# Two-corner rows in the gather table, no stored sums, and the norm's root by Newton steps on VectorE

**Profile.** How to read it: one execution, slowest core, us unless ns; L and a number is a source line. 1 busy time by engine, 2 the same in 40 slices (tenths; PEclk the granted TensorE clock), 3 DMA queues, 4 the chain that set the end, 5 groups by cost and what they waited for, 6 DMA issues and landing times. The chain is left out here.

```text
span 2962.6 us, 46488 instructions
## 1 busy us (share of the span) xinstructions
PE 2513.7 (85%) x14126; PEld 2137.4 (72%) x14126; DVE 1975.5 (67%) x5541; ACT 1801.4 (61%) x4192; POOL 1952.4 (66%) x1734
## 2 busy tenths in 40 slices
PE   7889778886799889978997899879987999699493
PEld 4555566765699779967986788669875998488483
DVE  4655578995678568856885688658865777565202
ACT  4545445553577567756774677557755776287393
POOL 2000377878766777777777777877787877763614
PEclk9989899998999999989998999899999999799697
DMA  8998899996899899989997999889988998796545
GB/s 268 293 313 267 257 393 404 395 364 224 334 362 333 265 345 391 374 275 339 386 382 262 334 367 391 277 312 382 376 294 303 360 384 321 268 369 210 172 155 153
DMA packets 427911, 937.13 MB, mean 316 GB/s; under 512 B 54024, under 2 KB 232712, under 8 KB 427408
## 3 DMA queue, kind: packets, MB, share of 16 engines
q0 software_dynamic: 190464, 671.20, 61.5%
q1 hardware_dynamic: 235296, 260.86, 26.6%
q10 hardware_dynamic: 1904, 2.11, 0.2%
HBM read 741.23 MB, written 192.76 MB: 315 GB/s over the span
## 5 line engine op out<-in xcount | busy, mean ns | idle before, releaser
L721 DVE SCALAR_TENSOR_TENSOR arena<-arena,plan_st 128x256 f32<-128x256 f32 x3456 | 1411.6, 479 | 480.1 <-ACT arena L447 476.7
L382 POOL DMA_INDIRECT arena<-corner_table,plan_st x1152 | 1301.9, 1130 | 430.9 <-issue 264.8
L778 PE MATMUL psum<-wc_sb,bt 128*128 128x256 f32 x4608 | 1189.4, 404 | 227.4 <-ACT bt L452 224.0
L778 PEld LDWEIGHTS psum<-wc_sb,bt 128*128 128x128 f32 x4608 | 892.4, 202 | 380.4 <-ACT bt L452 265.7
L447 ACT ACTIVATE arena<-arena,plan_st 128x256 f32<-128x256 f32 x1152 | 552.2, 505 | 645.8 <-DMA arena<-corner_table,plan_st 634.4
L408 POOL DMA_INDIRECT yg<-ysort,pos x256 | 280.0, 1094 | 201.9 <-issue 144.5
L854 PE MATMUL psum<-ident,arena 128*128 128x128 f32 x2304 | 361.6, 281 | 24.7 <-DVE arena L721 24.6
L854 PEld LDWEIGHTS psum<-ident,arena 128*128 128x128 f32 x2304 | 301.8, 147 | 93.1 <-issue 20.8
L452 ACT ACTIVATE bt<-psum 128x512 f32<-128x512 f32 x576 | 334.5, 581 | 34.5 <-PE psum L854 33.7
L396 POOL DMA_INDIRECT usort<-arena,pos x256 | 290.6, 1135 | 78.7 <-issue 77.4
L834 PE MATMUL psum<-xt,wcur 128*128 128x128 f32 x2624 | 327.1, 279 | 11.3 <-ACT hid L469 11.3
(11 more groups left out here) (99 smaller groups left out, 1842.3 us busy)
## 6 DMA issues: line engine op xcount, KB each, us to landing
corner_table<-arena SPq DMA_DIRECT2D x256, 256.0 KB, 4.4
xin<-usort SPq DMA_DIRECT2D x164, 256.0 KB, 6.7
ysort<-y SPq DMA_DIRECT2D x164, 256.0 KB, 6.0
arena<-in_x SPq DMA_DIRECT2D x64, 512.0 KB, 6.4
arena<-corner_table,plan_st POOLq DMA_INDIRECT x1152, 7.2
sums<-both SPq DMA_DIRECT2D x32, 512.0 KB, 7.5
acc<-sums SPq DMA_DIRECT2D x128, 128.0 KB, 5.8
out<-acc SPq DMA_DIRECT2D x128, 128.0 KB, 5.0
```

Source lines behind the costliest of these rows:

```text
L382: pool.indirect_dma_start(ring[v % RING], None, table, bass.IndirectOffsetOnAxis(ap=plan_st[:, v // HU, CORNERS, v % HU:v % HU + 1].bitcas ...
L721: dve.scalar_tensor_tensor(out=dst, in0=ring[v % RING][:, q * C:(q + 1) * C], scalar=plan_st[:, v // HU, q, v % HU:v % HU + 1], in1=dst, o ...
L778: ins = pe.matmul(psum[:, h, t * C:(t + 1) * C], bt[:, q % 2, n:n + P], wc_sb[:, w:w + C], start=False, stop=k9 == TAPS - 1 and k == KC - ...
```

**Starting point.**

| what | value |
|---|---|
| median of 3 runs (lowest to highest) | 2967.64 us (2960.43 to 2969.45) |
| the profiled execution's own time; its span | 2964.4 us; 2962.6 us |
| mean granted TensorE clock | 0.935 |
| busy: TensorE, VectorE, ScalarE, GpSimd | 85%, 67%, 61%, 66% of the span |
| memory read, written | 741.23 MB, 192.76 MB |
| transfers: gathers by software queue; the rest | 671.20 MB; 260.86 MB |
| first gather of GpSimd (its timeline) | 346.03 us |
| table writes; stores and loads of `sums` | 256 of 256 KB; 32 of 512 KB and 128 of 128 KB |
| TensorE for one expert tile, 400 to 2640 us (lines 834, 822, 819, 844: 246.0 + 252.4 + 105.3 + 76.0 us over some 125 tiles) | 5.4 us |

**Task.**

```python
# x: (4, 64, 64, 256) f32; 3x3 deformable convolution, then a mixture of 8 experts, top 2
x = x + deform_conv(_ln_c(x))        # offsets and mask from a plain 3x3 convolution
#   every output pixel and tap: 4 bilinear corners of the padded image, weighted, times kernel
t = tokens(x)                        # 16384 tokens of 256
n = _ln_t(t)                         # (t - mean) / sqrt(var + 1e-5)
out = n + sum over the 2 chosen experts of weight * (gelu(n @ w1[e] + b1[e]) @ w2[e] + b2[e])
x = t + out                          # both the token and its norm are added
```

**Modification.**

- A table row holds two corners (the two image rows of one column position); a gather reads two neighbouring rows, 4 x 256 floats, as one piece. The corner order in the plan is transposed to match.
- The ring of gathered tiles falls from 12 to 8. The super-block buffers rise from 7 to 12 and live until the combination.
- `sums` is gone: ScalarE makes token plus norm from the kept normalized token, mean and 1 + deviation, one slot before each combination.
- In the main stage VectorE makes the reciprocal root by a shift, a subtraction and four Newton steps of three operations; GpSimd's power is gone there. Norm, router and sort stand 7 slots sooner in the slot numbers, the scatters five (nine for the last group).
- The last two groups are of 2 + 2 super-blocks instead of 3 + 1, and the spacing of tiles and combinations differs. The zero fills of the sort buffers are issued in the first stage.

```diff
-PAD = H + 1
+PAD, WIDE = H + 1, W + 2
...
-RING = 12
-USES = UNITS // RING
+RING = 8
...
-GROUPS = ((0, 4), (4, 8), (8, 12), (12, 16), (16, 20), (20, 24), (24, 28), (28, 31), (31, 32))
-STEPS = (3.55, 3.55, 3.55, 3.55, 3.55, 3.0, 1.7, 1.0, 1.0)
-COMB_STEPS = (4, 4, 4, 4, 4, 3, 2, 1, 1)
+GROUPS = ((0, 4), (4, 8), (8, 12), (12, 16), (16, 20), (20, 24), (24, 28), (28, 30), (30, 32))
+STEPS = (3.55, 3.55, 3.55, 3.55, 3.55, 3.55, 1.4, 2.0, 1.0)
+COMB_STEPS = (3, 3, 3, 3, 3, 2, 1, 1, 1)
+SCATTERS = (24, 24, 24, 24, 24, 24, 24, 24, 20)
+SCATTER_STEPS = (1, 1, 1, 1, 1, 1, 1, 1, 0.5)
...
-UR = 7
+UR, KEPT = 12, 16
...
-X_LOAD, SUM0, SUM1, POW, PRE, BOTH, NORM, TURN, LOGIT, TOP = -9, -3, 4, 10, 9, 10, 12, 13, 17, 18
-HOT, COUNT, TW, STARTS, PLACE, POS, SCATTER = 19, 20, 20, 21, 22, 23, 29
+X_LOAD, SUM0, SUM1, NORM, TURN, LOGIT, TOP = -9, -3, 4, 5, 6, 10, 11
+HOT, COUNT, TW, STARTS, PLACE, POS = 12, 13, 13, 14, 15, 16
...
+NEWTON = 4
+ROOT = 2 + 3 * NEWTON
...
-        x = max(x + 1, group_slot(g) + tokens(g) + SCATTER + 1)
+        scatter_slot += [group_slot(g) + SCATTERS[g] + int(n * SCATTER_STEPS[g]) for n in range(tokens(g))]
+        x = max(x + 1, scatter_slot[-1] + 4)
...
-    table = nc.dram_tensor("corner_table", [BATCH * PAD * PAD, CORNERS * C], fp32, kind="Internal").ap()
+    table = nc.dram_tensor("corner_table", [BATCH * PAD * WIDE, 2 * C], fp32, kind="Internal").ap()
...
+                for j in (2 * i - 8, 2 * i - 7):
+                    if 0 <= j < len(fills):
+                        if j == 0:
+                            sp.wait_ge(s_row, 4)
+                        sp.dma_start(fills[j].rearrange("(p a) c -> p (a c)", a=2), xin[:, NXIN - 1, :]).then_inc(s_fill, 16)
...
-                    for q in range(CORNERS):
+                    for a in range(2):
...
+                            y0 = 2 * BT * jj + half + 1 - a
+                            dst = table_v[bb, y0:y0 + 2 * BT - 1:2, 1:1 + W, a, :].rearrange("t x c -> x t c")
                             sp.dma_start(dst, xb[r][half * W:(half + 1) * W, :, :]).then_inc(a_tab[r], 16)
...
+                    sp.wait_ge(acc_set, BT * (s - UR + 1))
                 sp.dma_start(u[s % UR], x_blocks[s]).then_inc(x_res[s % 2], 16)
...
-                if (s := super_at(slot, NORM)) is not None:
-                    sp.wait_ge(s_done, BT * (s + 1))
-                    sp.dma_start(sums[s], both[:].rearrange("p t c -> p (t c)")).then_inc(s_out, 16)
...
-                if (n := COMB_AT.get(slot + 2)) is not None:
-                    at(sp, out_done[n % NACC], 16 * (n // NACC))
-                    sp.wait_ge(s_out, 16 * (n // BT + 1))
-                    sp.dma_start(acc[:, n % NACC, :], sums[n // BT][:, n % BT * C:(n % BT + 1) * C]).then_inc(s_in[n % NACC], 16)
...
-                if (s := super_at(slot, POW)) is not None:
-                    pool.wait_ge(eps_done, s + 1)
-                    pool.tensor_tensor(out=rstd[:], in0=veps[:], in1=mhalf[:], op=ALU.pow).then_inc(rstd_done, 1)
...
-                            ring[v % RING], None, table,
+                            ring[r], None, table,
+                            bass.IndirectOffsetOnAxis(ap=plan_st[:, v // HU, CORNERS, v % HU:v % HU + 1].bitcast(i32), axis=0)).then_inc(g_ready[r], 16)
...
-                if (s := super_at(slot, BOTH)) is not None:
-                    act.wait_ge(pre, 2 * (s + 1))
-                    at(act, s_out, 16 * s)
-                    for t in range(BT):
-                        act.activation(both[:, t, :], u[s % UR][:, t, :], ACT.Identity, bias=nb[:, t:t + 1], scale=rs1[:, t:t + 1]).then_inc(s_done, 1)
+                if (n := COMB_AT.get(slot + 1)) is not None:
+                    s, t = divmod(n, BT)
+                    act.wait_ge(kept, 2 * (s + 1))
+                    at(act, out_done[n % NACC], 16 * (n // NACC))
+                    act.activation(acc[:, n % NACC, :], u[s % UR][:, t, :], ACT.Identity, bias=mean[:, s % KEPT, t:t + 1],
+                                   scale=std1[:, s % KEPT, t:t + 1]).then_inc(acc_set, 1)
...
+            def root(s):
+                k = [ROOT * s]
+                def link(ins):
+                    k[0] += 1
+                    ins.then_inc(rstd_done, 1)
+                    dve.wait_ge(rstd_done, k[0])
+                dve.wait_ge(eps_done, s + 1)
+                link(dve.tensor_scalar(half_bits[:], veps[:].bitcast(i32), 1, None, ALU.logical_shift_right))
+                link(dve.tensor_scalar(rstd[:].bitcast(i32), half_bits[:], -1.0, float(0x5f3759df), ALU.mult, ALU.add))
+                for _ in range(NEWTON):
+                    link(dve.tensor_tensor(slope[:], rstd[:], rstd[:], ALU.mult))
+                    link(dve.scalar_tensor_tensor(out=slope[:], in0=slope[:], scalar=-0.5, in1=veps[:], op0=ALU.mult, op1=ALU.mult))
+                    link(dve.scalar_tensor_tensor(out=rstd[:], in0=slope[:], scalar=1.5, in1=rstd[:], op0=ALU.add, op1=ALU.mult))
+                assert k[0] == ROOT * (s + 1)
...
-                    dve.wait_ge(s_in[n % NACC], 16 * (n // NACC + 1))
+                    dve.wait_ge(acc_set, n + 1)
...
-                if (s := super_at(slot, PRE)) is not None:
-                    dve.wait_ge(rstd_done, s + 1)
-                    dve.tensor_scalar(rs1[:], rstd[:], 1.0, None, ALU.add).then_inc(pre, 1)
-                    dve.scalar_tensor_tensor(out=nb[:], in0=mv[:, :, 0], scalar=-1.0, in1=rstd[:], op0=ALU.mult, op1=ALU.mult).then_inc(pre, 1)
                 if (s := super_at(slot, NORM)) is not None:
-                    dve.wait_ge(s_done, BT * (s + 1))
+                    root(s)
+                    dve.tensor_copy(mean[:, s % KEPT, :], mv[:, :, 0]).then_inc(kept, 1)
+                    dve.tensor_tensor(std[:], veps[:], rstd[:], ALU.mult).then_inc(s_std, 1)
                     for t in range(BT):
                         dve.tensor_scalar(u[s % UR][:, t, :], u[s % UR][:, t, :], mv[:, t, 0:1], rstd[:, t:t + 1],
                                           ALU.subtract, ALU.mult).then_inc(u_done, 1)
+                    dve.wait_ge(s_std, s + 1)
+                    dve.tensor_scalar(std1[:, s % KEPT, :], std[:], 1.0, None, ALU.add).then_inc(kept, 1)
```

More of the change, by code:

```diff
@@ L65, in schedule @@
 def schedule():
-    tile_slot, comb_slot, x, c = [], [], -1.0, -1
+    scatter_slot, tile_slot, comb_slot, x, c = [], [], [], -1.0, -1
     for g in range(len(GROUPS)):
-        x = max(x + 1, group_slot(g) + tokens(g) + SCATTER + 1)
+        scatter_slot += [group_slot(g) + SCATTERS[g] + int(n * SCATTER_STEPS[g]) for n in range(tokens(g))]
+        x = max(x + 1, scatter_slot[-1] + 4)
         for j in range(tiles(g)):
-            if j:
-                x += STEPS[g] if x < SLOTS else 1
+            x += STEPS[g] if j else 0
             tile_slot.append(int(x))
@@ L75, in schedule @@
         for n in range(tokens(g)):
-            if n:
-                c += COMB_STEPS[g] if c < SLOTS else 1
+            c += COMB_STEPS[g] if n else 0
             comb_slot.append(c)
-    return tile_slot, comb_slot
-TILE_SLOT, COMB_SLOT = schedule()
+    return scatter_slot, tile_slot, comb_slot
+SCATTER_SLOT, TILE_SLOT, COMB_SLOT = schedule()
 TILE_AT = {x: i for i, x in enumerate(TILE_SLOT)}
 COMB_AT = {c: n for n, c in enumerate(COMB_SLOT)}
+SCATTER_AT = {c: [n for n, d in enumerate(SCATTER_SLOT) if d == c] for c in SCATTER_SLOT}
 FIRST_TILE = [sum(tiles(h) for h in range(g)) for g in range(len(GROUPS) + 1)]
@@ L123, in metaformer_kernel @@
     AX = mybir.AxisListType
-    table = nc.dram_tensor("corner_table", [BATCH * PAD * PAD, CORNERS * C], fp32, kind="Internal").ap()
+    table = nc.dram_tensor("corner_table", [BATCH * PAD * WIDE, 2 * C], fp32, kind="Internal").ap()
     plans = nc.dram_tensor("plans", [SUPERS, P, 2 * PLAN], fp32, kind="Internal").ap()
-    sums = nc.dram_tensor("sums", [SUPERS, P, BT * C], fp32, kind="Internal").ap()
     sort_tiles = [max(tiles(g) for g in range(len(GROUPS)) if SORT_IN[g] == n) for n in range(2)]
@@ L131, in metaformer_kernel @@
     ysort = [nc.dram_tensor(f"ysort{n}", [tiles(n) * TILE, C], fp32, kind="Internal").ap() for n in range(NG)]
-    table_v = table.rearrange("(b y x) (q c) -> b y x q c", y=PAD, x=PAD, q=CORNERS)
+    table_v = table.rearrange("(b y x) (a c) -> b y x a c", y=PAD, x=WIDE, a=2)
     x_blocks = x.rearrange("b (n r) w c -> (b n) (r w) c", r=2 * BT).rearrange("n (t p) c -> n p t c", p=P)
@@ L155, in metaformer_kernel @@
         ut = sb("ut", [P, KC, BT * P])
-        both = sb("both", [P, BT, C])
         xin, xt, hid, y = sb("xin", [P, NXIN, 2 * C]), sb("xt", [P, 2, 2 * C]), sb("hid", [P, 2, 2 * C]), sb("y", [P, 2, 2 * C])
@@ L161, in metaformer_kernel @@
         veps, rstd, mhalf = sb("veps", [P, BT]), sb("rstd", [P, BT]), sb("mhalf", [P, BT])
-        rs1, nb = sb("rs1", [P, BT]), sb("nb", [P, BT])
+        std, slope, half_bits = sb("std", [P, BT]), sb("slope", [P, BT]), sb("half_bits", [P, BT], i32)
```

(69 more changed lines are left out.)

**Estimate beforehand.** No single engine was taken as the limit: DMA and TensorE near full in the offset stage, alternating in the main stage beside a busy GpSimd. Offset 20, main stage net 15 and tail 45 us gained make 80: 2885 us, range 2800 to 2965.

**Effect.** Change in run time: +4.8%.

The changed kernel took 3105.48 us (median of 4 runs, 3093.1 to 3108.0) against 2968.1 us for the kernel before: ratio 1.0475, 95% interval 1.0447 to 1.0502. The profiled execution took 3107.66 us with a span of 3105.9 us.

A forecast was written before the change was run, and what follows sets the result against it.

The forecast's parts named there:

- The ring of 8 lets gathers lead by 4 slots instead of 6: 10 us lost: Main stage: the smaller ring of gathered tiles shortens the gathers' lead from 6 slots to 4, costing 10 us.
- mostly in idle time: 15 us: Main stage: VectorE's 14 dependent small operations per super-block take near 3 us, 90 us in all, but cost only 15 us.
- The prediction's way to the other side: Main stage: gather landings and VectorE's root stop add 0.35 us on 576 slots, 200 us; about 3100 us; slower given 0.12.
- The offset stage, 20 us off: Stage up to about 346 us: table written in half the bytes, sort-buffer fills added; TensorE allows about a tenth, 20 us gained.
- The power taken from GpSimd, 35 us off: Main stage: 30 powers of 1161 ns leave GpSimd, which paces much of the stage; some 35 us gained.
- The stored sums and the fills, 5 us of queueing: Main stage: 33.5 MB of sums written and read back go, saving 5 us of DMA queueing; fills move into the offset stage.
- The tail, 45 us off: After the last sort: 12 tiles follow instead of 24, saving 65 us, of which some 20 return; 45 us gained.

**Why the prediction was wrong.**

The prediction was 2885 us, some 80 us faster; the kernel took 3105.48 us, 137 us slower.

**Main cause.** In the main stage a gather that GpSimd starts while VectorE runs multiply-adds without a gap waits for the end of the run, and the change made that costly in two ways that feed each other: the ring of gathered tiles cut from 12 to 8, and the norm moved right behind the residual's statistics. VectorE is then held for 6.4 us, the ring fills, and VectorE works it off in a run of up to 24; a gather that starts in it lasts until it ends (7.67 us instead of 0.94), and with only four slots of lead VectorE then idles some 7 us. One wait added on VectorE at each slot, which breaks the run and leaves ring, norm and root as changed, took the kernel from 3105.48 to 2945.31 us, ratio 0.9943 to the kernel before; gathers of over 3 us went from 36 to none. A ring of 12 put back (the experts' weight blocks overlap there to make room) gave 2985.82 us, norm, router and sort three slots later gave 2995.41 us, both together 2941.29 us. In that last kernel gathers of over 2 us still lose 172.1 us in all, so it is the blocking together with the short lead and the long hold that costs, not the blocking alone.

**The failed step: "The ring of 8 lets gathers lead by 4 slots instead of 6: 10 us lost".** The shorter lead was priced as if nothing held VectorE for long, and the router's earlier place was given no price at all; only the root was, "mostly in idle time: 15 us". On the kernel before the ring of 8 alone cost 89 us. With the early norm, the root and the rest of the change the main stage lost 164 us besides the 45 us by which its last super-block grew. The prediction's way to the other side, that with four slots of lead each gather's landing and the stop for the root show in the slot time, 0.35 us a slot and about 3100 us, came near in number: 2548.0 us over 576 slots is 4.42 us a slot against 4.06. Its mechanism was only in part the one measured, and the closeness is partly luck: the lead was too short, but some 0.08 us of the 0.36 belong to the longer last super-block, and it was the issue of gathers that came late, not their landing, whose median from issue was 6.3 us against 7.2 before. With the gap at each slot, and the same ring of 8, the main stage took 2383.3 us, 4.14 us a slot. Slower was given 0.12. The profile of before could have raised it: the gathers' mean of 1130 ns stood well above their median of 957 ns, and single ones lasted up to 10.0 us, so GpSimd was already being blocked, and a shorter lead covers less of that.

**The offset stage, 20 us off: nothing came.** Its end moved from 346.0 to 346.4 us, although the DMA share from 74 to 148 us fell from 0.95 to 0.72. A high share was taken for a bound; TensorE's 65.64 us there didn't move. Which engine sets that stage's pace was not tested.

**The power taken from GpSimd, 35 us off: not seen.** With the power put back and the norm three slots later the kernel took 2982.74 us, with the Newton root in the same late place 2995.41 us. The exchange gained nothing there and cost some 13 us. The prediction had 35 us gained and 15 us lost by it. The root's length was right: 14 small operations on VectorE in 3.0 us.

**The stored sums and the fills, 5 us of queueing:** no run isolates them. The bytes fell by 68 MB in all. With the gap at each slot the main stage still took 2383.3 us against 2338.8, about as much more as its last super-block grew by, so a gain of theirs doesn't show; whether the short ring takes one away again is open.

**The tail, 45 us off: right in kind, too large in size.** The prediction had 12 expert tiles follow the last sort instead of 24, 65 us less, of which 20 us return. Counted from the last gather, 29 tiles follow instead of 34; that stretch shrank by 66 us, and 45 us came back in the last super-block with its denser tiles and its scatters: some 21 us net. Up to 11.5 us of this may be only the ring's later issue, for with a ring of 8 alone the stretch shrank by as much. With the gap at each slot, 44.5 us more of main stage and 66 us less of tail make 22 us, near that kernel's lead of 18 us over the kernel before.

**What to carry to other kernels.**

Price a buffer's lead together with the longest hold of the engine that frees it, from the timeline around that hold and not from mean durations. When an engine that issues indirect transfers shows single issues several times their usual length, look for a gapless run of two-input operations on VectorE beside it; a wait at the boundary of each piece of work cost little here and let the issues through. And a DMA share near one does not show that a stage waits for its bytes: here the share fell from 0.95 to 0.72 and the stage took as long as before.

**What the runs showed of the hardware.**

GpSimd's gathers were held up for far longer than one instruction of VectorE. A multiply-add with two inputs in the on-chip buffer (SBUF) takes 478 ns, yet a gather that started in a run lasted until the run's end: 7.67 us in a run of 24, 12.42 us in a run of 36. With a wait for the last operation at each slot's boundary, VectorE's run behind the norm took 12.73 us for 30 multiply-adds instead of 9.58 us for 24, 0.42 against 0.40 us each, and no gather lasted over 3 us.

The Trainium skill, "SBUF — State Buffer", section "Who interferes with whom", says that a VectorE instruction with two inputs in SBUF contends with a GpSimd instruction that reads SBUF, that the port pair they share is an exclusive lock, and, of VectorE's two-port modes, that the loser blocks fully for the other's whole instruction. The blocked gathers, which read their row numbers from SBUF, agree with a full block (7.67 us instead of 0.94); that it spans a whole run of back-to-back instructions is what these traces add, and the measurement decides. That this port is the mechanism was not shown by a run of its own: the gap shows that the unbroken run does it, not through which port.
